# Values in two pieces of 130 columns, with v and A at other addresses, in a split-precision attention kernel

**Profile.** The page is one execution under the profiler, slowest core; times in us unless marked ns, Lnnn a source line. Parts: engine busy times, 40 slices in busy tenths (PEclk is TensorE's granted clock), DMA queues, the critical chain, the costliest instruction groups (busy, mean ns, idle before and its releaser), DMA issues.

```text
span 243.1 us, 5538 instructions
## 1 busy us (share of the span) xinstructions
PE 237.2 (98%) x2003; PEld 234.4 (96%) x2003; DVE 166.5 (68%) x418; ACT 153.9 (63%) x400; POOL 120.7 (50%) x101
## 2 busy tenths in 40 slices
PE   7999999999989999999999999999999999999994
PEld 7999999999989999999999999999999999999993
DVE  3387767776647776676677766766777667568683
ACT  4646666667566667766666677666666776666773
POOL 2384066643466544446665454456664544662240
PEclk9999999999999999999999999999999999999999
DMA  6900435456244555555354555445345544532304
GB/s 238 360 15 0 131 95 167 133 173 169 69 166 168 159 152 165 173 149 146 116 163 146 170 155 176 162 121 172 123 150 166 152 172 148 152 137 92 116 13 173
DMA packets 32714, 35.26 MB, mean 145 GB/s; under 512 B 4016, under 2 KB 19632, under 8 KB 32688
## 3 DMA queue, kind: packets, MB, share of 16 engines
q1 hardware_dynamic: 32256, 34.75, 45.3%
q10 hardware_dynamic: 432, 0.17, 0.3%
HBM read 18.65 MB, written 16.25 MB: 144 GB/s over the span
## 4 chain that ended last, share of the span: by engine, by line
ACT 43%; DVE 24%; DMA 11%; PE 10%; issue 7%; SPq 3%; POOL 1%; DVEq 0%
ACT a_cut L560 12%; DVE x_l L640 9%; ACT e_nat L550 7%; ACT x_h L530 7%; ACT t_h L536 7%; DVE neg_max L666 7%; DMA a_dram<-a_blocks 6%; ACT a_h L545 5%; ACT v_h L541 4%; DMA a_keys<-a_dram 4%; PE o_ps L289 3%; DVE neg_top L673 2%; DVE exp_bias L675 2%; SPq L215 2%; DVE r_den L679 2%
## 5 line engine op out<-in xcount | busy, mean ns | idle before, releaser
L252 POOL TENSOR_TENSOR a_l<-a_keys,a_h 128x512 fp32r<-128x512 f32 x30 | 38.8, 1292 | 94.6 <-ACT a_h L545 94.5
L550 ACT ACTIVATE e_nat<-s_ps,exp_bias 128x256 f32<-128x256 f32 x64 | 29.8, 471 | 64.7 <-DVE exp_bias L675 64.7
L262 POOL TENSOR_TENSOR x_h<-x_col,zeros 128x512 fp32r<-128x512 f32 x31 | 40.0, 1291 | 13.0 <-DMA x_col<-in_x_columns 9.1
L661 DVE STREAM_TRANSPOSE a_blocks<-a_cut 128x512 f32<-128x512 f32 x30 | 21.4, 712 | 33.8 <-ACT a_cut L560 33.7
L264 POOL TENSOR_TENSOR x_l<-x_col,x_h 128x512 fp32r<-128x512 f32 x31 | 40.4, 1304 | 2.4
L560 ACT ACTIVATE a_cut<-e_nat,neg_alpha_p,r_den 128x256 f32<-128x256 f32 x60 | 32.8, 595 | 6.9 <-DVE r_den L679 6.9
L640 DVE SCALAR_TENSOR_TENSOR x_l<-o_ps,rT,x_h 128x256 fp32r<-128x256 f32 x64 | 28.0, 480 | 9.5 <-ACT x_h L530 9.5
L647 DVE SCALAR_TENSOR_TENSOR t_l<-t_ps,h0T,t_h 128x256 fp32r<-128x256 f32 x64 | 28.1, 480 | 1.3 <-ACT t_h L536 0.8
L530 ACT ACTIVATE x_h<-o_ps,rT 128x256 fp32r<-128x256 f32 x64 | 27.1, 481 | 1.9 <-PE o_ps L289 1.4
L536 ACT ACTIVATE t_h<-t_ps,h0T 128x256 fp32r<-128x256 f32 x64 | 26.2, 459 | 1.4 <-PE t_ps L289 1.4
L289 PE MATMUL o_ps<-a_h,v_h 128*128 128x256 f32 x126 | 25.2, 281 | 1.0 <-ACT a_h L545 0.6
(11 more groups left out here) (113 smaller groups left out, 519.1 us busy)
## 6 DMA issues: line engine op xcount, KB each, us to landing
x_col<-in_x_columns SPq DMA_DIRECT2D x32, 256.0 KB, 3.4
out<-o_sb SPq DMA_DIRECT2D x31, 256.0 KB, 3.4
a_dram<-a_blocks SPq DMA_DIRECT2D x30, 256.0 KB, 2.2
a_keys<-a_dram SPq DMA_DIRECT2D x120, 64.0 KB, 2.0
wv_in<-in_wv_rows SPq DMA_DIRECT2D x2, 256.0 KB, 6.2
wk2T_in<-in_wk_columns SPq DMA_DIRECT2D x1, 257.0 KB, 5.3
we_in<-in_we_rows SPq DMA_DIRECT2D x1, 256.0 KB, 3.1
wp_in<-in_wp_rows SPq DMA_DIRECT2D x1, 256.0 KB, 3.5
```

What stands on the lines that cost most here:

```text
L252: nc.gpsimd.tensor_tensor(a_l[:, i % 2].rearrange("p k (s b j) -> p (k s) b j", s=ST, b=QB), keys_of(i), a_h[:, i % 2].bitcast(F32).rearra ...
L262: nc.gpsimd.tensor_tensor(x_h[:, j % 2], x_col[:, j % NX], zeros[:], ALU.add).then_inc(xh_done, 1)
L550: last = activation(e_nat[:, s, :], s_ps[:, s, :], ACT.Exp, bias=exp_bias[:, s:s + 1], accum_out=den[:, s:s + 1])
```

**Starting point.**

- time, median of 2: 243.69 us (242.65 to 244.73)
- profiled execution, its own time / its span: 244.89 / 243.1 us
- TensorE matmul busy: 237.2 us, 98%, 2003 instructions
- VectorE busy: 166.5 us, 68%
- ScalarE busy: 153.9 us, 63%
- GpSimd busy: 120.7 us, 50%
- granted clock of TensorE: 1.0

**Reference program.**

```python
u = gelu(cond @ W_proj + b_proj)
x = x + (u @ W_u)[:, None, :] + x @ W_e              # x1
Q2, K2 = x @ Wq2 + bq2, x @ Wk2 + bk2
V  = concat([cond, x]) @ Wv + bv
A  = softmax(Q2 @ K2.T / 16) - alpha * softmax(A1)   # A1 is uniform: all its rows are the same
x  = x + A @ V
```

**Modification.** The values' moving operand `wv_h` is laid out as two pieces per row block, 130 columns each: 128 columns of the weights, one column of the shift (the high part in the first piece, the low part in the second) and one of zeros. The result goes to two pieces in PSUM that start 256 columns apart, one in each half of the 512-column bank. The passes with the low weights come last, after both row blocks have had their four high passes. `wv_h` grows by 256 columns in each partition and a 40-column gap tile ahead of `v_h` is gone, so `v_h`, `v_l` and all tiles behind them lie 864 bytes further on.

```diff
-    VN, VS = D + 2, D + P
+    VN = P + 2
...
-        wv_h = sb("wv_h", [P, DT, VS], F32R)
+        wv_h = sb("wv_h", [P, DT, 2, D], F32R)
...
-        gap_behind_t = sb("gap_behind_t", [P, 40])
...
+        def pieces_of_row(ap):
+
+            return ap.rearrange("p k (h n) -> p k h n", h=2)
+
+        v_pieces = pieces_of_row(v_ps[:])
...
+            nc.gpsimd.memset(wv_h[:, :, :, P + 1:VN].bitcast(F32), 0.0).then_inc(pad_made, 1)
...
-                for k in range(ST):
-                    c0 = slice(k * P, (k + 1) * P)
-                    split_product(v_ps[:, k, 0:VN], [(x1_h[:, n, c, c0], wv_h[:, c, 0:VN]) for c in range(DT)])
-                    split_product(v_ps[:, k, 0:D], [(x1_h[:, n, c, c0], wv_l[:, c, :]) for c in range(DT)], start=False)
-                    last = split_product(v_ps[:, k, 0:VN], [(x1_l[:, n, c, c0], wv_h[:, c, 0:VN]) for c in range(DT)], start=False)
+                queries_of = [slice(k * P, (k + 1) * P) for k in range(ST)]
+                for k, c0 in enumerate(queries_of):
+                    split_product(v_pieces[:, k, :, 0:VN], [(x1_h[:, n, c, c0], wv_h[:, c, :, 0:VN]) for c in range(DT)]
+                                  + [(x1_l[:, n, c, c0], wv_h[:, c, :, 0:VN]) for c in range(DT)])
+                for k, c0 in enumerate(queries_of):
+                    last = split_product(v_pieces[:, k, :, 0:P], [(x1_h[:, n, c, c0], pieces_of_row(wv_l[:])[:, c]) for c in range(DT)], start=False)
...
-                copy(v_h[:, i % NV], v_ps[:, :, 0:D]).then_inc(vh_done, 1)
+                copy(pieces_of_row(v_h[:, i % NV]), v_pieces[:, :, :, 0:P]).then_inc(vh_done, 1)
...
-                tt(v_l[:, i % NV], v_ps[:, :, 0:D], v_h[:, i % NV].bitcast(F32), ALU.subtract).then_inc(vl_done, 1)
-                nc.vector.tensor_reduce(v_ps[:, :, VN + 2:VN + 3].rearrange("p s o -> p (s o)"), v_ps[:, :, D:VN], AX.X, ALU.add).then_inc(shift_done, 1)
+                tt(pieces_of_row(v_l[:, i % NV]), v_pieces[:, :, :, 0:P], pieces_of_row(v_h[:, i % NV].bitcast(F32)), ALU.subtract).then_inc(vl_done, 1)
+                nc.vector.tensor_reduce(v_ps[:, :, VN + 2:VN + 3].rearrange("p s o -> p (s o)"),
+                                        v_pieces[:, :, :, P:P + 1].rearrange("p s h o -> p s (h o)"), AX.X, ALU.add).then_inc(shift_done, 1)
```

More of the change, by code:

```diff
@@ L126, in build @@
         ones_made = sem("ones_made")
+        pad_made = sem("pad_made")
         zeros_made = sem("zeros_made")
@@ L463, in _ @@
             rows_of_x1(1)
+            pe.wait_ge(pad_made, 1)
             for n in ("vh", "vl", "w2h", "w2l"):
@@ L569, in _ @@
                 activation(h_h[:, t, :], v_ps[:, t, 0:D], ACT.Copy, scale=SCALE).then_inc(prep_sb["hh"], 1)
-            activation(wv_h[:, :, D:D + 1], v_ps[:, :, D:D + 1], ACT.Copy, scale=SCALE).then_inc(prep_sb["w2h"], 1)
+            activation(wv_h[:, :, 0, P:P + 1], v_ps[:, :, D:D + 1], ACT.Copy, scale=SCALE).then_inc(prep_sb["w2h"], 1)
             act.wait_ge(ld["wv2"], 16)
-            copy(wv_h[:, :, 0:D], wv2_in[:]).then_inc(prep_sb["vh"], 1)
+            copy(wv_h[:, :, :, 0:P], pieces_of_row(wv2_in[:])).then_inc(prep_sb["vh"], 1)
             act.wait_ge(prep_sb["h0"], 1)
@@ L712, in _ @@
                     op0=ALU.mult, op1=ALU.subtract).then_inc(prep_sb["hl"], 1)
-            stt(out=wv_h[:, :, D + 1:VN], in0=v_ps[:, :, D:D + 1], scalar=SCALE, in1=wv_h[:, :, D:D + 1].bitcast(F32),
+            stt(out=wv_h[:, :, 1, P:P + 1], in0=v_ps[:, :, D:D + 1], scalar=SCALE, in1=wv_h[:, :, 0, P:P + 1].bitcast(F32),
                 op0=ALU.mult, op1=ALU.subtract).then_inc(prep_sb["w2l"], 1)
@@ L717, in _ @@
             dve.wait_ge(prep_sb["vh"], 1)
-            tt(wv_l[:], wv2_in[:], wv_h[:, :, 0:D].bitcast(F32), ALU.subtract).then_inc(prep_sb["vl"], 1)
+            tt(pieces_of_row(wv_l[:]), pieces_of_row(wv2_in[:]), wv_h[:, :, :, 0:P].bitcast(F32), ALU.subtract).then_inc(prep_sb["vl"], 1)
             t_low(0)
```

**Predicted.** The prediction took TensorE, busy for 98% of the span, to bound the kernel. It counted about half of 1.9 us (values) and 1.5 us (mix), 1.7 us, from 243.69 to 242.0 us, range 239.7 to 245.2.

**Effect.** The kernel needs nearly the same time, 0.49% more.

The change made the kernel slower by half a per cent: 244.87 us (median of 39 runs) beside 243.77 us (38 runs) of the kernel before, a ratio of 1.0049 with a 95% interval of 1.0038 to 1.0061. Executions that the comparison counts as disturbed are left out of every ratio here, so ratios are compared and not medians.

A forecast was written before the change was run, and what follows sets the result against it.

The forecast's parts named there:

- The forecast's sum: Values' matmuls 1.9 us and mix's 1.5 us, about half of both counted: 1.7 us gained, from 243.69 to 242.0 us.
- TensorE bounds the kernel, busy for 98%.: Whole kernel: TensorE sets the end; VectorE's or ScalarE's cost of reading v in pieces is hidden unless it delays a matmul.
- Moving v and A may bring the mix from 1.41 to 1.36 us, worth 1.5 us.: Mix on TensorE: new places of v and A bring it to the others' pace, 0.05 x 30 = 1.5 us.
- The pieces may bring the values to the pace of the others, worth 1.9 us.: Values on TensorE: pieces and new order bring 1.42 us to the others' pace, 0.06 us x 32 = 1.9 us.
- The way to the other side that was named,: Values' matmuls: break in the moving operand costs 10 ns each, 3.8 us; with nothing won, about 247.5 us.

**Why the prediction was wrong in its direction.**

Forecast were 242.0 us, a gain of 1.7 us, with 239.7 to 245.2 as the range; measured were 244.87 us, on the other side of 243.77 us, with a ratio of 1.0049 (1.0038 to 1.0061). That 244.87 lies inside the range is owed to the width of the range, not to the mechanism.

**The main cause.** In this kernel TensorE runs the same matmuls on 256 columns at one of two paces, 113 or 118 ns from start to start, and keeps the pace over whole products until something turns it. The values in their new form (two pieces, low weights last) turn 113 into 118 and 118 into 113. So every second iteration runs almost wholly at 118 ns: iterations of 7.10 and 6.92 us alternate, 7.01 us on average, where the kernel before took 6.89 to 6.95. In their old form the values ended at 113 ns whatever they met: when a late operand had thrown the queries to 118 ns (0.47 us for four matmuls), the rows of x1 behind the values were back at 0.45 us.

**The step that failed.** The forecast's sum counted the change in the values' own twelve matmuls and in the twelve of the mix, and put the pace of all other matmuls at nothing without a reason. Measured, the values' own matmuls won nothing, and about four products of twelve behind them ran at 118 ns in place of 113 in every second iteration: 7.10 us beside 6.92.

The table shows what the values leave behind, by the pace of the queries ahead of them and of the rows of x1 behind them, in the traces of ten kernels. In the old order each row block has its passes with the high parts, with the low weights and with the low rows in turn; two pieces are pieces of 130 columns, 256 apart unless said otherwise; read is the weights in SBUF, written the result in PSUM:

| form of the values | time against before | 113 ahead | 118 ahead |
|---|---|---|---|
| one run of 258, old order (before; also with v and A moved) | 1; 0.9988 | 113 | 113 |
| one run of 258, low weights last | 1.0015 | 113, after five slow ones | not seen |
| two pieces, low weights last (after) | 1.0049 | 118 | 113 |
| two pieces, old order | 1.0140 | 113 | 118 |
| two pieces, old order, written as one run | 1.0138 | 113 | 118 |
| 260 read as one run, old order; written in halves, or as one run too | 0.9987; 1.0002 | 113 | 113 |
| 260 read as one run, written in halves, low weights last | 1.0152 | not seen | 118 |
| pieces 132 columns apart, old order | 1.0134 | 118 (once) | 118 |

The times follow the table: where the values end at 113 in both cases, the time is that of the kernel before; where they keep 118, it is 1.3 to 1.5% more; the kernel after, which alternates, lies between. How much is lost seems to hang also on when an operand first comes late: with two pieces in the old order the traced execution turned slow at 68 us and took 248.12 us, with the result written as one run it turned at 102 us and took 245.99. The kernel after with only v and A moved on by 160 bytes (1.0041) has the same values; there the start of the mix turns the pace back to 113 in each iteration, at 7.00 us.

Neither the order nor the pieces can be called the cause alone. The order alone changed nothing (1.0015) and the order taken out made it worse (1.0140); the pieced read taken out repaired the old order (0.9987) and made the new one worse (1.0152). What is shown is that the form of the values decides which pace TensorE leaves them with. Why a given sequence ends at one pace or the other stays open: the traces show no wait and no lower clock behind the slower pace. Weight loads last 187 to 188 ns at 113 and 187 to 193 ns at 118, which may follow from the pace as well as cause it.

**"TensorE bounds the kernel, busy for 98%."** The forecast started from TensorE as the engine that sets the end. This step failed too, and would have failed with a faster TensorE. Before the change, the chain that ended last gave ScalarE 43%, VectorE 24% and TensorE 10%. One round of ScalarE and VectorE (x_h, low part, maximum, bias, exponent, normalising, the high parts, next x_h) takes 6.92 us without waiting for TensorE, and that was the iteration. With v and A moved alone, TensorE needed only 6.87 us for an iteration without a wait, and the mean of undisturbed iterations stayed at 6.93. A busy share of 98% hid it: matmuls overlap, and in spite of the 0.03 us of waiting at the low part of A TensorE shows no idle time at all from 90 to 140 us. So a faster TensorE could win little, while a TensorE slower than 6.92 us costs at once: after the change the chain was 87% TensorE.

**"Moving v and A may bring the mix from 1.41 to 1.36 us, worth 1.5 us."** Right in a small part. The mix does take 1.36 us in the fast iterations of the kernel after. But only 0.02 of the 0.05 us came from the address: where it did not wait, the mix took 1.38 us before and 1.36 with v and A moved alone. The other 0.03 were a wait for the low part of A, which comes out of the round of ScalarE by way of GpSimd. The time with that move alone was 0.9988 (0.9950 to 1.0026).

**"The pieces may bring the values to the pace of the others, worth 1.9 us."** Wrong: entered at 113 ns they take 1.43 us in both forms, and entered at 118 they take 1.47 in the new form and 1.44 in the old. The PSUM page of the Trainium skill ("PSUM — Partial Sum Buffer", Specifications (TRN2)) says that a non-contiguous access pattern slows matmuls significantly. This case does not agree for a result written as two pieces of 130 columns: with the weights read as one run in the old order, the values took 1.44 us whether the result was written in two halves (0.9987) or side by side (1.0002).

**The way to the other side that was named,** 10 ns for the break in each of the values' matmuls, had no row to take its price from, and was looked for in the wrong place. The values' own matmuls paid nothing when entered at 113 ns, and at 118 about 3 ns each (1.47 us for twelve, beside 1.43 to 1.44 with the weights read as one run). The matmuls behind them paid more, 4 to 5 ns each (1.41 in place of 1.36 us for twelve).

**Why the loss is only 1.1 us.** By the undisturbed iterations it would be about 0.09 us x 27 = 2.4 us. The likely reason is argued from one trace of each kernel and not shown for the other executions. A round that waits for TensorE leaves time elsewhere. In the trace after, the low part of A was ready about 0.7 us ahead of its use from 100 us on, and in the one before mostly 0.1 to 0.2 us ahead (end of GpSimd's subtraction to the first matmul on it). Between 50 and 213 us the profiled execution before had six iterations of 7.05 to 8.13 us, most of the excess at the mix, where A came late; the one after had none above 7.10.

The page on TensorE of the Trainium skill ("TensorE: Matmul & The Clock Gate", Back-to-back issue gap) gives a gap of N / 2.4 + 2.5 ns for a single matmul by itself at full clock, an estimate of 109 ns for 256 columns, and says that in a stream of weight loads and matmuls the spacing is set by both. The traces agree in that the stream here is slower than 109 ns; they show two spacings, 113 and 118 ns, for the same matmuls, each with its weight load.

**What to carry to other kernels.**

Read the chain that ended last before the busy shares: an engine at 98% can be waiting in small pieces for a round of two other engines, and then its gains are worth nothing and its losses count. Judge a reshaped matmul by the pace of the matmuls behind it as well as by its own, from the distance between starts, over several iterations and not one. An address gap or an order tuned by trial belongs to the whole sequence: here the change with its order undone (1.0140) and the change with its read in pieces undone (1.0152) were both slower than the whole (1.0049), so such edits are timed singly and together.

**What the runs showed of the hardware that was not expected.**

TensorE has two lasting paces for the same matmul at a granted clock of 1.0: twelve matmuls on 256 columns take 1.36 or 1.41 us. In the trace of the pieces in the old order it changed once, at a mix whose low part of A was ready 0.15 us ahead of its use, and then kept 118 ns for more than 150 us. It was turned back by other passes: by the values in their old form, by the first groups of the rows of x1 in the kernel after (0.48 us, then 0.46 and 0.45), and near the start of the mix in the kernel after with v and A 160 bytes further on (1.39 us, then 0.45 us a group).

A read in two pieces of 130 columns hardly lengthened the matmuls that made it. Entered at 113 ns, the twelve took 1.43 to 1.45 us with pieces 256 columns apart and 1.44 with one run; entered at 118, 1.47 with pieces 256 apart, 1.43 with pieces 132 apart and 1.43 to 1.44 with one run. But in the old order it decided over 1.4% of the time: one run 0.9987, two pieces 256 columns apart 1.0140, two pieces 132 apart 1.0134.
